# Dropping VectorE's wait for its own preceding instruction at six places of an attention and ternary-FFN layer

### What is the reference?

```python
x = x + attn(layernorm(x), w_qkv, w_out)          # x: 16 x 2048 x 1024
x = x + ffn(layernorm(x), W1, b1, W2, b2)

# attn: 16 heads of 64, query i sees keys j with i-128 < j <= i, softmax, w_out

def bitlinear(x, W, b):
    w_scale = clip(mean(abs(W)), 1e-5)
    Wq = clip(round(W / w_scale), -1, 1) * w_scale          # ternary weights
    x_scale = clip(max(abs(x), axis=-1), 1e-5)
    xq = clip(round(x * 127 / x_scale), -128, 127) * (x_scale / 127)
    return xq @ Wq.T + b
# ffn: h = gelu(bitlinear(x, W1, b1)); bitlinear(h, W2, b2);  W1 4096 x 1024, W2 1024 x 4096
```

### What does the change do?

Six kinds of VectorE operation no longer wait for the instruction before them: the sum of absolute values, sgnA, sgnB, the copy of a transposed weight piece out of PSUM, the first of the three small operations that finish the second layernorm's statistics, and the minimum that follows the maximum in the FFN's front. The sum of absolute values gets an explicit wait for the last reader of its output cell, and the minimum an explicit wait for the load of its input. No arithmetic changes.

```diff
@@ -327,6 +327,7 @@
             "wq_rd": {0: None, 1: None},
             "w2st_rd": {0: None, 1: None},
             "ndma": 0,
+            "acc_rd": None,
             "cursor": 0,
             "pend": [],
         }
@@ -401,11 +402,13 @@
                 op("dve", lambda e, s=wstage[slot]: e.tensor_reduce(
                     out=accw[:, 4:5], in_=s, axis=AX.X, op=ALU.add,
                     apply_absolute_value=True),
-                    waits=[(dP[slot], ld), (sV, ms["memset"])])
+                    waits=[(dP[slot], ld), (sV, ms["memset"]),
+                           pst["acc_rd"]], nosync=True)
                 v = op("dve", lambda e, a=accw[:, src_s:src_s + 1],
                        b=accw[:, dst_s:dst_s + 1]:
                        e.tensor_tensor(out=b, in0=a, in1=accw[:, 4:5],
                                        op=ALU.add), inc=sV)
+                pst["acc_rd"] = (sV, v)
                 pst["acc"][kind] = cnt + 1
                 pst["stg_rd"][slot] = (sV, v)
                 ms["abs_%s_last" % kind] = v
@@ -419,10 +422,10 @@
                     out=sgnA, in0=s, scalar1=b, scalar2=0.5,
                     op0=ALU.mult, op1=ALU.is_ge),
                     waits=[(dP[slot], ld), (sV, ms["wsc_%d" % g]),
-                           pst["sgn_rd"]])
+                           pst["sgn_rd"]], nosync=True)
                 va = op("dve", lambda e, s=wstage[slot], b=bc: e.tensor_scalar(
                     out=sgnB, in0=s, scalar1=b, scalar2=-0.5,
-                    op0=ALU.mult, op1=ALU.is_ge), inc=sV)
+                    op0=ALU.mult, op1=ALU.is_ge), inc=sV, nosync=True)
                 pst["stg_rd"][slot] = (sV, va)
                 v = op("dve", lambda e, o=wqch[wqs]: e.scalar_tensor_tensor(
                     out=o, in0=sgnA, scalar=-1.0, in1=sgnB,
@@ -453,14 +456,15 @@
                         out=d,
                         in_=p[:, 0:512].rearrange("p (c h) -> p c h", c=4)),
                         waits=[(sP, pv), (sV, ms["wcast_v"]),
-                               (sA, ms["wcast_a"])], inc=sV)
+                               (sA, ms["wcast_a"])], inc=sV, nosync=True)
                     psum_free[key] = (sV, v)
                 else:
                     db, s8 = i // 8, i % 8
                     st = i % 2
                     v = op("dve", lambda e, o=w2st[st], p=sp: e.tensor_copy(
                         out=o, in_=p[:, 0:512]),
-                        waits=[(sP, pv), pst["w2st_rd"][st]], inc=sV)
+                        waits=[(sP, pv), pst["w2st_rd"][st]], inc=sV,
+                        nosync=True)
                     psum_free[key] = (sV, v)
                     dst = w2t_d.rearrange("p (c d) -> p c d", c=32)[
                         :, s8 * 4:s8 * 4 + 4, db * 128:(db + 1) * 128]
@@ -817,7 +821,7 @@
             op("dve", lambda e, c=cl, t_=t: e.tensor_scalar(
                 out=statsN[:, t_:t_ + 1], in0=c[:, CEL2 + 1:CEL2 + 2],
                 scalar1=-1.0 / D, scalar2=None, op0=ALU.mult),
-                waits=[(sA, ms[("ln2a", t)])])
+                waits=[(sA, ms[("ln2a", t)])], nosync=True)
             op("dve", lambda e, c=cl, t_=t: e.tensor_tensor(
                 out=c[:, CEL2 + 2:CEL2 + 3], in0=statsN[:, t_:t_ + 1],
                 in1=statsN[:, t_:t_ + 1], op=ALU.mult))
@@ -1013,7 +1017,8 @@
                 waits=[(dL, x1_ld[t]), (sA, ms.get(("gelu", t - 2, 3), 0)),
                        (sP, ms.get(("sT1", t - 2), 0))])
             op("dve", lambda e, x=x1s(t), c=cl: e.tensor_reduce(
-                out=c[:, FQ + 1:FQ + 2], in_=x, axis=AX.X, op=ALU.min))
+                out=c[:, FQ + 1:FQ + 2], in_=x, axis=AX.X, op=ALU.min),
+                waits=[(dL, x1_ld[t])], nosync=True)
             op("dve", lambda e, c=cl, t_=t: e.tensor_tensor(
                 out=c[:, FQ + 2:FQ + 3], in0=c[:, FQ:FQ + 1],
                 in1=statsN[:, t_:t_ + 1], op=ALU.add))
```

### What did one profiled run look like?

The page is one execution under the profiler, slowest core; times in us unless marked ns, Lnnn a source line. Parts: engine busy times, 40 slices in busy tenths (PEclk is TensorE's granted clock), DMA queues, the critical chain, the costliest instruction groups (busy, mean ns, idle before and its releaser), DMA issues.

```text
span 3207.1 us, 41422 instructions; the slowest of 8 cores (3198.0 to 3207.1 us)
## 1 busy us (share of the span) xinstructions
PE 2238.1 (70%) x13019; PEld 1074.0 (33%) x13196; DVE 2039.1 (64%) x3711; ACT 1065.5 (33%) x2064; POOL 18.0 (1%) x36
## 2 busy tenths in 40 slices
PE   0366666666666666666566488888888888888886
PEld 0133333333333333333333133333333333333332
DVE  1245545544556566565656588777777887777775
ACT  1344544544434343443434122222222222222221
POOL 0000000000000000000000000000000000000000
PEclk9877787787776777767677699999999999999999
DMA  4222122212211111122222400000000000000000
GB/s 164 82 75 66 66 66 66 74 62 72 67 53 53 53 60 60 53 79 76 70 76 72 148 14 27 27 27 27 27 24 16 27 27 27 27 27 27 24 17 20
DMA packets 94348, 170.73 MB, mean 53 GB/s; under 512 B 41138, under 2 KB 41394, under 8 KB 93619
## 3 DMA queue, kind: packets, MB, share of 16 engines
q1 hardware_dynamic: 84480, 125.86, 13.0%
q10 hardware_dynamic: 5044, 25.44, 2.3%
q0 software_dynamic: 4608, 16.78, 1.3%
HBM read 126.09 MB, written 41.95 MB: 52 GB/s over the span
## 4 chain that ended last, share of the span: by engine, by line
PE 54%; DVE 18%; ACT 11%; issue 10%; DMA 4%; DVEq 1%; ACTq 0%; SPq 0%; POOLq 0%
PE psC L1186 14%; PE psA L979 8%; PE psB L979 7%; PE psA L552 5%; ACT hqT L1169 4%; PE psB L552 4%; PE psC L783 3%; PE psC L552 3%; DVE probs L709 2%; DVE wqch L427 2%; DVE cells L657 2%; ACT probs L679 2%; ACT probsT L741 2%; DMA wstgB<-wqkv 2%; DVE sgnA L418 2%
## 5 line engine op out<-in xcount | busy, mean ns | idle before, releaser
L1186 PE MATMUL psC<-W2qT,hqT 128*128 128x512 bf16 x1984 | 468.2, 383 | 128.0 <-ACT hqT L1169 125.4
L1186 PEld LDWEIGHTS psC<-W2qT,hqT 128*128 128x128 bf16 x2048 | 189.5, 98 | 359.1 <-issue 157.5
L979 PE MATMUL psA<-W1qT,xqT 128*128 128x512 bf16 x992 | 259.9, 406 | 3.3 <-issue 2.5
L979 PE MATMUL psB<-W1qT,xqT 128*128 128x512 bf16 x1008 | 242.4, 380 | 0.8
L1003 DVE TENSOR_REDUCE cells<-h_sb 128x1 f32<-128x1024 f32 x128 | 150.2, 1212 | 136.8 <-ACT h_sb L996 136.8
L759 PE MATMUL psC<-probsT,v_hist 128*64 128x128 bf16 x1024 | 75.1, 289 | 204.9 <-ACT probsT L741 204.9
L951 DVE TENSOR_TENSOR tib<-t1a,tfb 128x1024 f32<-128x1024 f32 x160 | 196.0, 1225 | 17.0 <-DVE tfb L950 0.5
L570 DVE CAST k_sb<-psB 128x1024 bf16<-128x1024 f32 x32 | 39.2, 1224 | 223.8 <-PE psB L552 223.8
L552 PE MATMUL psA<-wqkv_sb,xlnT 128*128 128x512 bf16 x481 | 168.2, 525 | 10.0 <-issue 8.7
L1169 ACT ACTIVATE hqT<-psF 128x1024 bf16<-128x1024 bf16 x64 | 65.5, 1023 | 325.6 <-PE psF L1159 325.6
L1169 ACT ACTIVATE hqT<-psD 128x1024 bf16<-128x1024 bf16 x64 | 65.5, 1023 | 314.1 <-PE psD L1159 314.1
(11 more groups left out here) (159 smaller groups left out, 3729.2 us busy)
## 6 DMA issues: line engine op xcount, KB each, us to landing
wstage<-w SPq DMA_DIRECT2D x256, 256.0 KB, 2.8
xin<-xc SPq DMA_DIRECT2D x32, 512.0 KB, 4.2
x1sp<-x1b SPq DMA_DIRECT2D x32, 512.0 KB, 2.9
y<-outbuf POOLq DMA_DIRECT2D x32, 512.0 KB, 4.9
x1b<-x1sp SPq DMA_DIRECT2D x22, 512.0 KB, 4.1
w2td<-w2st SPq DMA_DIRECT2D x64, 128.0 KB, 2.0
W2qT<-w2td ACTq DMA_DIRECT2D x4, 2048.0 KB, 14.6
wstgA<-wqkv ACTq DMA_DIRECT2D x8, 768.0 KB, 4.5
```

Of the source, the lines that this page charges most:

```text
L979: e.matmul(out=p[:, nn * 512:(nn + 1) * 512], lhsT=xqT[:, cc * 128:(cc + 1) * 128], rhs=W1qT[:, cc * HF + jj * 1024 + nn * 512: cc * HF + ...
L1186: pv = op("pe", lambda e, nn=n, kk=k: e.matmul(out=psC[:, nn * 512:(nn + 1) * 512], lhsT=hqT[:, kk * 128:(kk + 1) * 128], rhs=W2qT[:, kk * ...
```

### What were the times without the change?

| | before |
|---|---|
| time, median of 3 (lowest to highest) | 3209.42 us (3208.87 to 3209.59) |
| the profiled execution: time / span of its slowest core | 3208.79 / 3207.1 us |
| spans of the eight cores | 3198.0 to 3207.1 us |
| TensorE busy, attention part (0 to 1880 us) / FFN part (1880 to 3207 us) | 1146.26 / 1091.84 us |
| VectorE busy, the same two parts | 1007.96 / 1031.10 us |
| mean granted TensorE clock, the same two parts | 0.76 / 0.98 |
| chain that ended last, shares by engine | PE 54%, DVE 18%, ACT 11%, issue 10%, DMA 4% |

### What was predicted before the run?

The prediction put VectorE in the chain between attention's softmax steps, and TensorE as the FFN's bound. Savings of 37 us (quantizing tiles) and 8 (summing) made 45, less 4 for other waits: 3168 us, between 3150 and 3190.

### Faster or slower?

Change in run time: -1.9%.

The kernel after takes 3149.70 us (median of 10 runs, lowest 3146.63), against 3209.56 us before (10 runs): a ratio of 0.9814, 95% interval 0.978 to 0.9847. That is 60 us less, where 41 were forecast. In some executions of either kernel the cores of one die are granted a lower clock and the time is longer; all traces compared here are of executions without that. The mean of the eight cores' spans in the profiled executions went from 3203.1 to 3142.1 us.

The account below looks back on a forecast made before the run.

Parts of the forecast that it names:

- The price of one wait: VectorE in attention: a dropped wait is worth 0.10 + 0.08, about 0.18 us; a duplicate only 0.08 us.
- The places on the path: Three pairs in each of 16 quantizing attention tiles, two in each of 16 summing tiles; the 32 FFN minima give nothing.
- the terms of the sum: Attention tiles: 2.3 x 16 = 37 us for quantizing, 0.5 x 16 = 8 us for summing, together 45 us.
- The two copies out of PSUM at the tile's end: End of a quantizing attention tile: freeing the copies adds about 0.3 us to the saving.
- The copies inside the tile: Inside a quantizing attention tile: these copies wait for TensorE and give nothing.
- The 4 us taken off for waits of other engines: Taken from the 45 us for places where another engine or a load ends the wait instead.
- the clock: TensorE in attention: no gain counted; q product read as 4.8 us at half clock, k product 3.6 at full.
- The way to a slower time: Large attention matmuls fall to half clock, 1.2 us more in each of 16 tiles, near 3228 us; chance of slower 0.04.

### Why was the prediction right in kind and too small in size?

The forecast was 3168 us, between 3150 and 3190; the kernel took 3149.7 us. The direction held, and the gain of 60 us was half again the 41 forecast.

**The main cause.** VectorE's operations between the softmax steps of attention are on the path, and a wait of VectorE for its own preceding instruction costs about 0.2 us there. With only the two sign comparisons of a weight piece (sgnA and sgnB) freed of it, the kernel took 3177.9 us, 32 us less. With everything else freed and those two put back, the mean span of the cores was 27.3 us less. By that measure the two make 59.5 of the full change's 61.0 us. Small operations added to the full change on the same stretch, 217 of them and 57.4 us long by their own rows, made it 55.4 us slower again.

**The price of one wait: right, a little low.** It was read as a gap of 0.10 us behind the instruction waited for, plus an overlap of 0.08 that two instructions without a wait have. After the change sgnB starts 0.39 us after sgnA, where it was 0.59: 0.20 us. The sgnA of a pair's second weight piece keeps an explicit wait for the instruction before it and loses only the duplicate; that gained 0.07 us, where 0.08 was forecast. The Trainium skill, VectorE: DVE Perf Modes, section "The DRAIN you can't avoid", says that chaining operations without semaphores skips nothing and that a semaphore costs nothing extra; it compares copies with a semaphore after each and after the last only. Here every instruction raises its semaphore in both kernels and only the wait was dropped, and the wait has a price: 0.59 against 0.39 us from start to start for the same two operations. The measurement decides. The same section also says that a next operation that isn't held back starts earlier, and with that the trace agrees: sgnB starts 0.08 us before the end of sgnA (1118.79 against 1118.40 + 0.47).

**The places on the path: right.** Named were three pairs of weight tasks in a tile that quantizes, two in a tile that sums absolute values, nothing for the fourth pair and nothing in the FFN. With 96 waits dropped in the fourth pairs and the FFN alone the kernel took 3210.1 us, no change; in the fourth pair VectorE was done 0.46 us sooner and waited 0.62 us longer for TensorE's k product. In the full change the stretch with the FFN went from 1413.6 to 1412.8 us.

**The first step that failed: the terms of the sum, nearly all a little small.** The saving of a quantizing tile was put at 2.3 us; 3.15 was measured (50.4 / 16), and 2.84 without the share of the clock, which is the next step's. The forecast gave sgnA and sgnB 1.86 us of it; freed alone, they brought 2.1. The two copies out of PSUM at the tile's end were put at 0.3; from the end of the cast of v ahead of them to the next reduction it took 1.43 us before and 0.99 after, means of the eight cores: 0.44. The copies inside the tile were put at nothing, since they wait for TensorE, but the second of a pair came 0.07 us sooner: the wait that was dropped had long been satisfied, and still cost time behind the one for TensorE. For a summing tile 0.5 us was forecast, and 0.66 measured without the clock. Together that is 45 + 10 = 55 us and not 37 + 8 = 45. The 4 us taken off for waits of other engines were not lost.

**The second step that failed: the clock, put at nothing and named only as a danger.** The q product (16 matmuls of 128x512 that make the queries of the next tile) comes after a stretch in which TensorE is busy only about half the time and granted half its clock (13.1 of 24 us busy at a granted clock of 0.50, from 1080 to 1104 us of the trace before, core 2). The prediction read one of them as 4.8 us at half clock. Only its first part is: the granted clock was 0.50 from 1104.0 to 1107.2 us of that trace and 1.00 from 1107.4 on, while the recorded matmuls of the q product ran from 1104.5 to 1109.3. Where in the product the rise falls sets its length. In sum over tiles 1 to 31, on the six cores whose trace has all its matmuls, it took 174.7 us before and 166.3 after, 8.4 us less. ScalarE's copy of q stands idle until it ends (8.05 us in that tile), and the k product follows later, so it is counted in full; that it is worth its whole length was not tested by itself.

The cause of this part is open. It is not the two sign comparisons by themselves: with them alone freed the q product took 174.1 us. With everything but them freed it took 169.4. With the added operations, which brought a quantizing tile back to 55.6 of its old 56.1 us, it took 166.3 as in the full change, so in those tiles the tile's length doesn't seem to decide; in the summing tiles its mean did go most of the way back (5.78 us before, 5.55 after, 5.69 with them). Which of the other waits moves it was not tried.

**The account.** Waits 55 us and clock 8, less the 3.5 us by which the weights' load at the start took longer, give the 60 us. That start took 1.7 to 2.7 us longer in the four experiments too, the one without effect among them. The 55 is what the stretches leave over once the clock's share is taken off. The parts measured in other ways come near it: for a quantizing tile 2.1 us from the run with the two comparisons alone and 0.8 (13.2 / 16) from the run with all but them, 2.9 against 2.84.

**The way to a slower time** (more matmuls at half clock, ending near 3228 us) did not come about; the clock went the other way.

### What carries over to other kernels?

A blanket wait of an engine for its own last instruction is worth taking out operation by operation, where the data allow it, but only where that engine's stretch is on the path: first look what ends the idle time behind the stretch. Price it from two pairs in the trace, one with the wait and one without, start to start, and count it once for each operation on the path. Where another wait for the same instruction stays, count only the duplicate (0.07 us here), and count as much for a wait that is already satisfied behind one for another engine. When the work around a clock change moves, its matmuls can gain or lose as well; give that a term of its own in both directions.

### What did the runs show of the hardware that wasn't expected?

A wait that is already satisfied is not free behind another. The second copy out of PSUM starts 0.17 us after the end of TensorE's transposes before (1104.29 to 1104.46 us on core 2) and 0.10 us after it in the kernel after (1122.59 to 1122.69), though its own engine's last instruction had ended well ahead; and a comparison that still waits for the instruction just before it starts 0.11 us after it, and not 0.18. Two VectorE instructions with no wait between them overlap in the records: sgnB starts 0.39 us after a sgnA of 0.47.

The q product's mean length in single tiles before lies between 4.76 and 6.28 us, by where the clock rises in it. Dropping waits of VectorE moved its sum over 31 tiles on TensorE by 8.4 us, and adding 57 us of work to VectorE afterwards left that sum where it was.

Records can be missing in a way that looks like a difference: on two of the eight cores the first matmul of every q product from tile 1 on has no record, and the product seems some 13 us shorter in sum (161.9 against 175.2 us on cores 2 and 1 before). Counting the records first (481 and 512) shows it.
